# Taking the rounding offset of the second activations off on GpSimd instead of correcting for it with TensorE

### What is the reference?

```python
x = x + attention(layernorm(x))                 # first half of the kernel, untouched
def act_quant(x):
    scale = 127.0 / clip(max(abs(x), axis=-1), 1e-5)
    return clip(round(x * scale), -128, 127) / scale
def weight_quant(w):
    scale = 1.0 / clip(mean(abs(w)), 1e-5)
    return clip(round(w * scale), -1, 1) / scale
h = act_quant(layernorm(x)) @ weight_quant(w1).T      # 1024 -> 4096
h = silu(depthwise_conv1d(h, conv_w, 3 taps over tokens) + conv_b)
x = x + act_quant(h) @ weight_quant(w2).T             # 4096 -> 1024
```

### Which lines change?

ScalarE's rounding signals a new semaphore, `rounded`. GpSimd waits for it, adds -1536 to the 128x1024 float16 tile in place, and signals `hq_ready`, on which TensorE waits; 128 such passes, 16 for each token tile. The column sums (64 products), their copy by VectorE and the correcting products (64) are gone, and the first product of each bank starts it. VectorE's wait for a free half of `f_hs` is now on `rounded`. The clearing of the tiles' edges is interleaved with the new passes on GpSimd.

```diff
--- before
+++ after
@@ -930,18 +927,6 @@
                                   start=(fc == 0), stop=(fc == 7))
                 h.then_inc(w1_ps, 1)
 
-            def column_sums(i):
-                if i == 0:
-                    pe.wait_ge(av_out, 8 * NTL)
-                if i % 8 == 0:
-                    pe.wait_ge(w2_loaded[i // 8], 16)
-                for oh in range(2):
-                    h = pe.matmul(ops[:, oh * 512:(oh + 1) * 512], ident_bf[:, :],
-                                  w2q[:, i * 1024 + oh * 512:i * 1024 + (oh + 1) * 512],
-                                  start=(i == 0), stop=(i == 31), skip_group_check=True)
-                if i == 31:
-                    h.then_inc(cs_ps, 1)
-
             def max_turn(T):
                 pe.wait_ge(h_ready, min(32 * T + 36, NG))
                 pe.wait_ge(mx_ready, T + 1)
@@ -963,27 +948,24 @@
                 half, glob = divmod(r, 16)
                 P = 2 * T + half
                 if m == 0:
-                    pe.wait_ge(cs_ready, 1)
+                    pe.wait_ge(av_out, 8 * NTL)
                     pe.wait_ge(xqT_out, NU)
+                if m < 16 and m % 4 == 0:
+                    pe.wait_ge(w2_loaded[m // 4], 16)
                 if half == 0:
                     pe.wait_ge(hq_ready, 16 * T + glob + 1)
                 for vv in range(2):
                     v = 2 * half + vv
-                    if glob == 0:
-                        for bank in (2 * vv, 2 * vv + 1):
-                            if P > 0:
-                                pe.wait_ge(fin_done, 4 * (P - 1) + bank + 1)
-                            pe.matmul(ops[:, bank * 512:(bank + 1) * 512], neg[:, :],
-                                      cs[:, (bank % 2) * 512:(bank % 2 + 1) * 512],
-                                      start=True, stop=False, skip_group_check=True)
                     for l in range(2):
                         hc = 2 * glob + l
                         for oh in range(2):
                             bank = 2 * vv + oh
+                            if hc == 0 and P > 0:
+                                pe.wait_ge(fin_done, 4 * (P - 1) + bank + 1)
                             h = pe.matmul(ops[:, bank * 512:(bank + 1) * 512],
                                           hq[:, hc * 512 + v * 128:hc * 512 + (v + 1) * 128],
                                           w2q[:, hc * 1024 + oh * 512:hc * 1024 + (oh + 1) * 512],
-                                          start=False, stop=(hc == 31), skip_group_check=True)
+                                          start=(hc == 0), stop=(hc == 31), skip_group_check=True)
                     if vv == 0 and between is not None:
                         between()
                 h.then_inc(w2_ps, 1)
@@ -992,8 +974,6 @@
                 T, hc = divmod(G, 32)
                 if G < NG:
                     w1_chunk(G)
-                if 6 <= G < 38:
-                    column_sums(G - 6)
                 if hc == 4 and T == 1:
                     max_turn(0)
                 if hc == 5 and 1 <= T <= NTL:
@@ -1121,7 +1101,7 @@
                 if T >= 1:
                     act.wait_ge(w2_ps, 32 * (T - 1) + 16 + j + 1)
                 act.activation(hq[:, j * 1024:(j + 1) * 1024], hsc[:, (q % 2) * 1024:(q % 2 + 1) * 1024],
-                               AF.Copy, bias=1536.0).then_inc(hq_ready, 1)
+                               AF.Copy, bias=1536.0).then_inc(rounded, 1)
 
             act.wait_ge(fc_loaded, 48)
             act.wait_ge(cw_scaled, 1)
@@ -1205,9 +1185,21 @@
                     for q in range(4):
                         load_weights(3, q)
                     value_bias()
+            def take_offset(q):
+                j = q % 16
+                gp.wait_ge(rounded, q + 1)
+                gp.tensor_scalar(hq[:, j * 1024:(j + 1) * 1024], hq[:, j * 1024:(j + 1) * 1024],
+                                 -1536.0, None, ALU.add).then_inc(hq_ready, 1)
+
+            clear_edge(0)
             for T in range(NTL):
-                if T % NCT == 0 or T % NCT == NCT - 1:
-                    clear_edge(T)
+                for j in range(16):
+                    if T >= 1:
+                        take_offset(16 * (T - 1) + j)
+                if T + 1 < NTL and (T + 1) % NCT in (0, NCT - 1):
+                    clear_edge(T + 1)
+            for j in range(16):
+                take_offset(16 * (NTL - 1) + j)
 
         @block.vector
         def _(ve):
@@ -1523,7 +1515,7 @@
                 T, j = divmod(q, 16)
                 ve.wait_ge(s2_ready, T + 1)
                 if q >= 2:
-                    ve.wait_ge(hq_ready, q - 1)
+                    ve.wait_ge(rounded, q - 1)
                 ve.tensor_tensor(hsc[:, (q % 2) * 1024:(q % 2 + 1) * 1024].rearrange("p (l c) -> p l c", l=2),
                                  pair(q).rearrange("p (l c) -> p l c", l=2),
                                  bass.AP(S2b[:, :].tensor, 0, [[512, 128], [0, 2], [1, 512]]),
@@ -1545,7 +1537,6 @@
                             x2t[:, vv * D + oh * 512:vv * D + (oh + 1) * 512],
                             ALU.mult, ALU.add).then_inc(fin_done, 1)
 
-            ve.memset(neg[:, :], -1536.0)
             ve.wait_ge(fc_loaded, 48)
             ve.tensor_scalar(cw_t[:, :], cw_t[:, :], mw[:, 0:1], None, ALU.mult).then_inc(cw_scaled, 1)
             for G in range(NG + LAG + 1):
@@ -1577,10 +1568,6 @@
                     right_tap(G - 2)
                 if 1 <= T <= NTL and 5 <= hc < 21:
                     quant_scale(16 * (T - 1) + hc - 5)
-                if G == 38:
-                    ve.wait_ge(cs_ps, 1)
-                    ve.tensor_copy(cs[:, 0:512], ops[:, 0:512])
-                    ve.tensor_copy(cs[:, 512:1024], ops[:, 512:1024]).then_inc(cs_ready, 1)
     es_f.close()
 
     es.close()
```

More of the change, by code:

```diff
@@ L494, in build_program @@
     ident_f32 = fsb("f_idf", [128, 128], F32)
-    neg = fsb("f_ng", [128, 128], BF16)
     sm = fsb("f_sm", [128, 16], F32)
@@ L509, in build_program @@
     S2b = fsb("f_s2", [128, 512], F32)
-    cs = fsb("f_cs", [128, D], BF16)
     halo = fsb("f_ha", [128, 64], F16)
@@ L539, in build_program @@
     hq_ready = sem("hq_ready")
-    cs_ps = sem("cs_ps")
-    cs_ready = sem("cs_ready")
+    rounded = sem("rounded")
     w2_ps = sem("w2_ps")
```

### What does the profiler show before the change?

How to read it: one execution, slowest core, us unless ns; L and a number is a source line. 1 busy time by engine, 2 the same in 40 slices (tenths; PEclk the granted TensorE clock), 3 DMA queues, 4 the chain that set the end, 5 groups by cost and what they waited for, 6 DMA issues and landing times.

```text
span 2087.1 us, 43204 instructions; the slowest of 8 cores (2073.5 to 2087.1 us)
## 1 busy us (share of the span) xinstructions
PE 1921.2 (92%) x13506; PEld 956.4 (46%) x13506; DVE 1557.9 (75%) x2814; ACT 1345.0 (64%) x1866; POOL 65.0 (3%) x168
## 2 busy tenths in 40 slices
PE   6889999999896999998767989999999999999998
PEld 2334445454442444444435634444456544444443
DVE  3586676685685878767568998888979697888971
ACT  2516768888650677878854776675757576676751
POOL 1110000000000100000000000000000000000000
PEclk9999999999998999999779999999999999999999
DMA  8534434444524344465537100101010101100001
GB/s 149 136 111 139 132 124 145 142 124 133 140 71 79 114 119 130 122 187 157 155 112 112 36 1 31 56 31 56 20 37 31 56 31 45 43 31 31 31 31 51
DMA packets 125693, 181.87 MB, mean 87 GB/s; under 512 B 15648, under 2 KB 65184, under 8 KB 125472
## 3 DMA queue, kind: packets, MB, share of 16 engines
q1 hardware_dynamic: 119040, 170.69, 28.3%
q0 software_dynamic: 2304, 8.39, 2.5%
q10 hardware_dynamic: 4128, 0.02, 0.2%
HBM read 145.49 MB, written 41.96 MB: 90 GB/s over the span
## 4 chain that ended last, share of the span: by engine, by line
PE 74%; DVE 8%; issue 6%; DMA 5%; ACT 4%; DVEq 2%; SPq 1%; POOL 0%; ACTq 0%; POOLq 0%
PE f_op L983 19%; PE f_hp L918 15%; PE a_fp L781 10%; PE a_lp L734 7%; PE a_av L756 6%; PE a_fp L793 5%; PE a_fp L836 4%; ACT a_pt L1031 2%; PE f_hp L928 2%; PE f_hp L926 2%; DMA w_s<-a_w 2%; DMA a_vw<-vw 2%; ACT f_ab L1115 1%; PE a_fp L805 1%; DMA a_xr<-x 1%
## 5 line engine op out<-in xcount | busy, mean ns | idle before, releaser
L1031 ACT ACTIVATE a_pt<-a_lp,a_cb 128x1024 bf16<-128x1024 f32 (+3 forms) x640 | 607.2, 987 | 116.0 <-PE a_lp L734 105.9
L983 PE MATMUL f_op<-f_w2q,f_hq 128*128 128x512 fp8e4 x2048 | 481.2, 379 | 0.0
L918 PE MATMUL f_hp<-f_xq,f_w1q 128*128 128x512 bf16 x1536 | 365.9, 380 | 2.8 <-DVE f_s L1520 0.9
L983 PEld LDWEIGHTS f_op<-f_w2q,f_hq 128*128 128x128 f16 x2048 | 199.4, 97 | 229.9
L756 PE MATMUL a_av<-a_v,a_pt 128*128 128x65 bf16 x4352 | 244.2, 197 | 32.4 <-ACT a_pt L1031 16.8
L756 PEld LDWEIGHTS a_av<-a_v,a_pt 128*128 128x128 bf16 x4352 | 201.0, 100 | 157.0 <-issue 96.4
L1098 ACT ACTIVATE f_tp<-f_h,f_cb,f_cw 128x512 f32<-128x512 f16 x256 | 207.3, 810 | 67.0 <-DVE f_h L1460 66.0
L734 PE MATMUL a_lp<-a_q,a_k 64*128 64x512 bf16 (+3 forms) x1280 | 236.6, 367 | 10.0 <-ACT a_pt L1031 8.5
L918 PEld LDWEIGHTS f_hp<-f_xq,f_w1q 128*128 128x128 fp8e4 x1536 | 149.6, 98 | 188.7 <-issue 8.3
L1460 DVE TENSOR_TENSOR f_h<-f_hp,f_g 128x512 f16<-128x512 f32 x192 | 132.0, 687 | 88.3 <-PE f_hp L918 85.5
L1474 DVE SCALAR_TENSOR_TENSOR f_tp<-f_h,f_cw,f_tp 128x512 f32<-128x512 f16 x256 | 190.2, 743 | 0.8 <-ACT f_tp L1098 0.8
(11 more groups left out here) (120 smaller groups left out, 1998.8 us busy)
## 6 DMA issues: line engine op xcount, KB each, us to landing
a_ws<-w SPq DMA_DIRECT2D x256, 256.0 KB, 3.0
a_xr<-x SPq DMA_DIRECT2D x64, 256.0 KB, 3.5
out<-f_ob SPq DMA_DIRECT2D x32, 512.0 KB, 3.0
a_xl<-x SPq DMA_DIRECT2D x30, 512.0 KB, 4.5
x_s<-a_x SPq DMA_DIRECT2D x32, 256.0 KB, 3.4
xq_s<-a_xt SPq DMA_DIRECT2D x16, 512.0 KB, 4.7
w_s<-a_w SPq DMA_DIRECT2D x128, 64.0 KB, 2.9
f_x<-x_s SPq DMA_DIRECT2D x32, 256.0 KB, 4.1
```

Of the source, the lines that this page charges most:

```text
L918: h = pe.matmul(hps[:, po:po + 512], w1q[:, hc * 1024 + fc * 128:hc * 1024 + (fc + 1) * 128], xqt[:, xo + fc * 514 + 2:xo + fc * 514 + 514 ...
L983: h = pe.matmul(ops[:, bank * 512:(bank + 1) * 512], hq[:, hc * 512 + v * 128:hc * 512 + (v + 1) * 128], w2q[:, hc * 1024 + oh * 512:hc * ...
L1031: act.activation(ptil[:, (st % 4) * 1024:(st % 4 + 1) * 1024].rearrange("p (h q) -> p h q", h=2)[:, :, o:512], Lps[:, (st % 2) * 1024:(st ...
```

### What were the times without the change?

| | before |
|---|---|
| median of 3 runs | 2086.2 us |
| the profiled execution's own time | 2088.68 us |
| its span on the slowest core | 2087.1 us |
| TensorE busy | 1921.2 us (92%) |
| VectorE busy | 1557.9 us (75%) |
| ScalarE busy | 1345.0 us (64%) |
| GpSimd busy | 65.0 us (3%) |

### What happened to the run time?

New time over old: 1.0241, so slower.

The changed kernel takes 2136.85 us against 2086.39 us (medians of 4 each): ratio 1.0241, 95% interval 1.0218 to 1.0265. Some executions run with one die at a lower clock and take longer, one of the changed kernel (2332.49 us) and three of five of the kernel without the passes (2211.54 us and more) among them, and the ratios and traces here leave them out.

What follows compares the result with a forecast made beforehand. TensorE was taken to set the pace in the span's second half, held by VectorE where the scaling runs. 2086 us less 17 saved plus 96 added (100 less 10 of slack, plus 6) gave 2165 us, range 2066 to 2225.

Steps and rivals of the forecast that it cites:

- The savings: Second half of the span: correcting products, copy of the sums and the wait around it removed, about 17 us saved.
- the column sums were worth nothing: First tile: removing the 64 column sums counted as 0, VectorE being as busy there as TensorE.
- The correcting products: TensorE's path in the second half of the span: 64 products at 0.216 us each, 13.8 us saved.
- The 3 us for the copy of the sums and the wait around it: First tile: removing VectorE's copy of the column sums and the wait around it saves 3 us.
- That a pass and an operation with two SBUF inputs exclude each other: VectorE's taps, maximum and scaling against GpSimd's pass: the two exclude each other; about 0.9 us lost a chunk.
- What the block costs: Scaling halves: VectorE loses about 0.9 us in each of 16 chunks of 7 tiles, 100 us, less 10 of slack.
- The length of a pass: GpSimd's pass over 128x1024: estimated at 1.0 to 1.6 us from ScalarE's 1.04 and VectorE's 1.22 us.
- the two chunks between rounding and use: Strongest way to the other side: the pass's latency fits there and slows nothing, only savings stay, 2069 us.
- The last tile was put at 6 us: Last tile's scaling, which runs back to back: some 6 us more lost by VectorE.

Runs made afterwards that it cites:

- without passes: Changed kernel with GpSimd's 128 passes left out, TensorE waiting on ScalarE's rounding and the offset left in the output: 2074.86 and 2078.78 us.

### Why was the prediction right in direction and range, and what it had wrong?

The prediction was slower, 2165 us, by a block of VectorE, with 2066 to 2225 as the range; measured were 2136.85 us.

**Main cause.** GpSimd's passes cost 60.5 us of the feed-forward stage (867.2 us from the first copy of a tile's scales to the end without them, 927.7 with them, each on the slowest core), and what the change saves is 7; on most cores, whose last tile without passes is 1.8 us shorter, it is 62 and 9. Below, the body is that stage up to the last tile's scale copy, and the last tile what follows. Two mechanisms share the cost. One is the block of VectorE, whose operations with two SBUF inputs are held up by a pass: with the passes kept but written to a scratch tile, so that TensorE did not wait for them, VectorE was busy 49.5 us longer than without passes (1605.1 against 1555.6), and the stage took 29.9 us more (897.1 us). The other is the length of the pass on TensorE's path: the remaining 30.6 us (927.7 - 897.1), of which 13.5 lie in the body and 17.1 in the last tile. With GpSimd filling scratch for about as long, which blocks nothing, and TensorE waiting for it, the wait alone cost 40.3 us. The two overlap in the body: 30.1 and 22.3 us alone, 43.6 together. So their shares there are a range and not one number: with the second products two chunks later, which took away TensorE's waits for the passes, 24.2 us of the 43.6 stayed, and 19.4 came back.

**The savings, said to be 17 us: the term was mis-sized.** That the column sums were worth nothing held: the first tile took 97.5 us from its first product to its scale copy with them and 96.9 without, with VectorE busy 74.4 and 74.3 of 81.5 us. The correcting products were put at their full 13.8 us, but with them gone TensorE waited 12.7 us for its output banks, for 8.5 before; they had stood partly inside that wait. The 3 us for the copy of the sums and the wait around it agree with what the trace before has (two copies of 0.68 us and a wait of 1.6), but no run shows what they were worth by themselves. Without passes the stage took 867.2 us against 874.2.

**That a pass and an operation with two SBUF inputs exclude each other: right, but only for a part of the pass.** The maximum went from 0.68 to at most 1.52 us, taps from 0.74 to at most 1.53 and a scaling from 1.22 to at most 1.80, while the PSUM read, which has one SBUF input, stayed at 0.69 at most. Fills in place of the passes, which read nothing, stretched none of these operations. The Trainium skill ("SBUF — State Buffer", section "Who interferes with whom") has it that a VectorE instruction with two SBUF inputs contends with a GpSimd instruction that reads SBUF and not with one that only writes; these runs agree. The Trainium skill ("SBUF — State Buffer", section "SBUF: two separate sides") has the port held for the whole instruction; here GpSimd's pass did not block so long, since the longest block was 0.84 us of a pass of 2.77.

**What the block costs, said to be 0.9 us a chunk and 90 us in all: three times too much.** No row stood for the 0.9 us; it was near the longest block, 0.84, but not the mean. VectorE was busy 51.8 us longer with the 128 passes than without them (1607.4 against 1555.6), 0.40 us a pass. One pair of chunks shows why by its timeline: the first pass held the maximum up by 0.84 us; the second began beside a running scaling, and there it was the pass that took longer (3.82 us in the records for 2.77), then came the PSUM read that it does not block, and VectorE lost 0.18 us. Of what VectorE lost, some went into slack: alone, the block cost 30.1 us in the body.

**The length of a pass, estimated at 1.0 to 1.6 us from ScalarE's and VectorE's operations: wrong, and with it two steps.** It took 2.77 us at the shortest and 3.17 in the mean. The sum had no term for TensorE's wait in the body, as if the two chunks between rounding and use would hold it. They do not: TensorE waited 24.6 us in 71 waits there, and with the second products 42 chunks behind the first instead of 40 these waits vanished and the kernel took 2118.15 us. The last tile was put at 6 us, as a slower scaling; it lost 17, because its 16 passes come at 2.85 us or more each, and TensorE needs 1.73 us for what one feeds.

So 2165 came 28 us too high by errors that partly cancel: 60 us too much for the block (90 against 30) on one side, some 25 too little for the wait (13.5 in the body and 11 in the last tile) and 7 to 10 too much saved on the other. The direction and the block are owed to the mechanism; that the sum came so near is in part luck.

### What carries over to other kernels?

Before a pass goes onto an idle GpSimd, look at what else reads SBUF twice on VectorE in that stretch and whether VectorE sets the pace there; an idle engine is not free if it reads through what a busy one needs. Then set the length of the pass against the distance in time between its producer and its user, and against the user's own pace in the stretch where nothing else fills the gap, as in the last tile here. A product that restarts an output bank may stand in a wait; taking it out gives back only what lies outside.

### What did the runs show of the hardware that was not expected?

- GpSimd's tensor_scalar over float16 took 2.77 us for 128x1024 and 1.49 for 128x512 at the shortest: 2.5 ns an element and 0.21 us fixed. A fill of 128x1024 float16 took 0.95 us.
- The block that it puts on VectorE grows with the columns but is far shorter than the instruction: at most 0.84 us in the first case and, with the pass written aside, 0.36 on the taps and 0.43 on a scaling in the second. In the mean of the 128 passes aside VectorE was busy 0.39 us longer for each in the first case and 0.15 in the second. That this is the time of the pass's read was not shown by itself.
- Which side waits depends, by the timeline, on who came first: beside a scaling that was already running the pass took 1.05 us longer, and beside a maximum that began with it 0.54 us; an operation of VectorE's that came after a pass had begun took up to 0.84 us longer.
